# An audio tower on one core: a linear attention block, an iterated inverse and eight experts, with the expert stream and its end reordered and the gram products on four tiles

**Trace summary.** One profiled execution on the slowest core, in us unless ns is written; L12 is line 12 of the kernel. 1 busy time (PEld: TensorE's weight loads), 2 busy tenths in 40 slices (PEclk: granted clock), 3 DMA queues, 4 the chain that ended last, 5 costly groups with the idle time before them and its releaser, 6 DMA issues. The chain is left out here.

```text
span 661.7 us, 40356 instructions
## 1 busy us (share of the span) xinstructions
PE 598.0 (90%) x17421; PEld 487.7 (74%) x17421; DVE 383.1 (58%) x1100; ACT 368.8 (56%) x718; POOL 312.1 (47%) x448
## 2 busy tenths in 40 slices
PE   1899999999799998998999999999999999888775
PEld 1688888887476766987887887887887888656554
DVE  4455565554365584586378587677776874522222
ACT  1355555553667375477378577677677673332332
POOL 2766666772367366356257366456556542000000
PEclk9999999999899798799699999999999999999999
DMA  2500000000000000011011111011110110000000
GB/s 60 142 16 13 11 11 19 1 2 2 3 1 3 3 0 3 28 40 34 21 51 32 32 32 52 24 41 33 43 40 29 36 43 3 12 1 12 1 13 11
DMA packets 23363, 15.74 MB, mean 24 GB/s; under 512 B 2796, under 2 KB 22788, under 8 KB 23300
## 3 DMA queue, kind: packets, MB, share of 16 engines
q1 hardware_dynamic: 21476, 12.27, 6.6%
q0 software_dynamic: 672, 2.12, 1.1%
q10 hardware_dynamic: 1152, 0.53, 0.3%
HBM read 13.44 MB, written 1.48 MB: 23 GB/s over the span
## 5 line engine op out<-in xcount | busy, mean ns | idle before, releaser
L451 POOL TENSOR_TENSOR T<-Q,W 128x368 f32<-128x368 f32 x192 | 182.5, 967 | 172.0 <-issue 149.4
L594 ACT ACTIVATE Q<-P 64x368 f32<-64x368 f32 x384 | 195.3, 508 | 92.3 <-DVE P L806 83.7
L938 PEld LDWEIGHTS bank<-P 46*46 46x46 f32 x6144 | 158.7, 124 | 41.0 <-issue 33.8
L938 PE MATMUL bank<-P 46*46 46x46 f32 x6144 | 173.1, 211 | 11.3 <-issue 4.4
L938 PE MATMUL bank<-W 46*46 46x46 f32 x6144 | 171.6, 211 | 1.7 <-issue 1.7
L938 PEld LDWEIGHTS bank<-W 46*46 46x46 f32 x6144 | 155.3, 125 | 1.4 <-issue 1.3
L796 DVE SCALAR_TENSOR_TENSOR W<-Q,bank 128x368 f32<-128x368 f32 x192 | 101.9, 531 | 29.8 <-PE bank L938 23.2
L629 ACT ACTIVATE hT<-bank,b_sb 128x360 f32<-128x360 f32 x128 | 69.6, 559 | 71.3 <-PE bank L938 68.8
L806 DVE SCALAR_TENSOR_TENSOR P<-T,bank 128x368 f32<-128x368 f32 x160 | 85.1, 532 | 37.2 <-PE bank L938 34.2
L904 DVE SCALAR_TENSOR_TENSOR acc<-bank,wt,acc 120x128 f32<-120x128 f32 x144 | 41.6, 344 | 55.6 <-PE bank L938 55.6
L938 PEld LDWEIGHTS bank<-w_sb,hT 128*128 128x128 f32 x348 | 41.0, 191 | 31.6 <-issue 31.3
(11 more groups left out here) (131 smaller groups left out, 779.8 us busy)
## 6 DMA issues: line engine op xcount, KB each, us to landing
w2c<-in_L_ffn_w SPq DMA_DIRECT2D x35, 128.0 KB
w1c<-in_L_ffn_w SPq DMA_DIRECT2D x35, 128.0 KB, 2.0
w_sb<-in_L_ffn_w POOLq DMA_DIRECT2D x2, 1024.0 KB, 7.4
pat<-in_x SPq DMA_DIRECT2D x24, 60.0 KB
out<-outb SPq DMA_DIRECT2D x24, 60.0 KB
wqkv_sb<-in_L_attn_w_qkv ACTq DMA_DIRECT2D x1, 192.0 KB, 2.8
band<-scratch SPq DMA_DIRECT2D x2, 66.1 KB
cn<-in_consts ACTq DMA_DIRECT2D x1, 72.0 KB, 2.1
```

The costliest lines, as they stand in the source:

```text
L451: pool.tensor_tensor(out=T[g], in0=Q[g], in1=W[g], op=ALU.add).then_inc(s_t[g], 1)
L594: ins = act.activation(Q[g][to, :, :], P[g][fro, :, :], ACT.Copy, scale=T_IN)
L938: return pe.matmul(out, lhsT, rhs, start=start, stop=stop, skip_group_check=True)
```

**Starting point.**

- median of 3 runs: 657.82 us (656.82 to 659.13)
- the profiled execution: 663.52 us, span 661.7 us
- mean granted TensorE clock: 0.966
- busy, share of the span: TensorE 90%, weight loads 74%, VectorE 58%, ScalarE 56%, GpSimd 47%
- stage A: to about 161 us
- between the stages: 161 to 168 us
- iteration, 8 blocks: 168 to 553 us
- tail: 553 to 662 us

**Reference program.**

```
h = patches(x) @ W + b                                     # 45 patches of 128 per sequence
n = layernorm(layernorm(h)) * gamma + beta, padded to 64 rows
q, k, v = split(n @ w_qkv)                                 # 8 heads of 16
a2 = softmax(q_l @ k_l.T)                                  # per sequence and head
z = pinv(a2), 6 steps:  xz = a2 @ z
      z = 0.25 * z @ (13 I - xz @ (15 I - xz @ (7 I - xz)))  # start: a2.T / (largest row sum * largest column sum, over all)
h = h + layernorm(h) + (attn1 @ (z @ (attn3 @ v)) + conv(v)) @ w_out + b_out
x2 = layernorm(h)
weights = softmax over the 2 largest of x2 @ gate_w + gate_b
out = h + sum over 8 experts e of weights[e] * (relu(x2 @ w1[e] + b1[e]) @ w2[e] + b2[e])
```

**Modification.**

- Stage A: the products of the odd slots go to the other two tiles of the array (upper to lower, lower to upper) and into bank 1, those of the even slots stay. `gram_out` becomes three instructions: 128 partitions x 248 elements from bank 7, and twice 64 x 248 from bank 1, with the halves swapped back. `products` raises its semaphore twice. The patch embedding moves from bank 1 to bank 2.
- Between the stages: the four memsets of VectorE are gone; TensorE waits for ScalarE's last evacuations.
- The expert stream begins one block (6 steps) earlier, with 6 steps that compute on zeros (`IDLE`): `xnT` has a zeroed block in place 0, `hT` is zeroed, ScalarE and VectorE skip these steps. So the loop over blocks 3 to 7 becomes a loop over blocks 1 to 7, and the code for blocks 1 and 2 is gone. The real expert steps stay where they were, at steps 12 to 75. SyncE fetches 42 and 42 weight tiles of 128 KB instead of 35 and 35.
- The tail: up of step `i` stands before down of step `i - 1`; `relus` and `mix` change their half-steps with it, and `xn_here` of the last block stands after the `relus`.

The core of the diff:

```diff
-BEGIN = 2 * ITERS
-LOOPED = (BLOCKS - 2) * ITERS
+IDLE = ITERS
+BEGIN = ITERS
+TAIL = BLOCKS * ITERS
+LOOPED = TAIL - BEGIN
...
             def gram_out(i):
-                act.wait_ge(s_g, i + 1)
-                act.activation(rows3(gram, i, SL), bank[7][:, 0:SL * NY].rearrange("p (s n) -> p s n", s=SL),
-                               ACT.Copy).then_inc(s_gram, 1)
+                act.wait_ge(s_g, 2 * i + 2)
+                to = rows3(gram, i, SL).rearrange("p (s a) n -> p s a n", a=2)
+                act.activation(to[:, :, 0, :], bank[7][:, 0:SL // 2 * NY].rearrange("p (s n) -> p s n", n=NY),
+                               ACT.Copy).then_inc(s_gram, 1)
+                for here, there in swaps:
+                    act.activation(to[here, :, 1, :], bank[1][there, 0:SL // 2 * NY].rearrange("p (s n) -> p s n", n=NY),
+                                   ACT.Copy).then_inc(s_gram, 1)
...
-                wait_apart(pe, met, (s_xte, i + 1), (s_vx, i + 1), (s_gram, i))
+                wait_apart(pe, met, (s_xte, i + 1), (s_vx, i + 1), (s_gram, 3 * i))
                 for s in range(SL):
-                    ins = pair(bank[7], s * NY, XT[b][:, s, DH:NY], XT[b][:, s, 0:NY])
-                ins.then_inc(s_g, 1)
+                    c = slice(s // 2 * NY, s // 2 * NY + NY)
+                    for a, (lo, hi) in enumerate(halves):
+                        to = halves[1 - a] if s % 2 else halves[a]
+                        ins = mm((bank[1] if s % 2 else bank[7])[to[0]:to[1], c], XT[b][lo:hi, s, DH:NY],
+                                 XT[b][lo:hi, s, 0:NY])
+                    if s >= SL - 2:
+                        ins.then_inc(s_g, 1)
...
-            dve.wait_ge(s_vals, BLOCKS)
-            dve.wait_ge(s_qk, 3 * BLOCKS)
-            dve.wait_ge(s_xt, BLOCKS * GR)
-            for g in range(NG):
-                dve.memset(bank[g][:, :], 0.0).then_inc(s_psum, 1)
...
-            pe.wait_ge(s_psum, 8 + NG)
+            pe.wait_ge(s_vals, BLOCKS)
+            pe.wait_ge(s_qk, 3 * BLOCKS)
+            pe.wait_ge(s_gram, 3 * BLOCKS * GR)
...
-            with pe.Fori(3, BLOCKS) as blk:
+            with pe.Fori(1, BLOCKS) as blk:
                 i = blk * ITERS
                 even(i, blk)
-                down_here(i - BEGIN - 1)
+                down_here(i - BEGIN)
...
-            for i in range(BLOCKS * ITERS, BEGIN + STEPS + 1):
+            for i in range(TAIL, BEGIN + IDLE + STEPS + 1):
                 c, k = turned_of(i // ITERS), i % ITERS
-                for j in range(2):
-                    m = expert_step(i - 1 + j)
-                    if m is not None:
-                        (up_there if j else down_there)(m)
-                    if c is not None:
-                        pieces(c, k, j)
+                if expert_step(i) is not None:
+                    up_there(expert_step(i))
+                if c is not None:
+                    pieces(c, k, 0)
+                down_there(expert_step(i - 1))
+                if c is not None:
+                    pieces(c, k, 1)
```

More of the change, by code:

```diff
@@ L323, in store, with up_weights, down_weights @@
                     sp.dma_start(dst, outb[:, t, :]).then_inc(s_out, 16)
[L325 to L340, removed]
+            def up_weights(q):
+                wait(sp, s_up, 2 * q)
+                sp.dma_start(w1c[:, :], w1[real(q)[1], :, :]).then_inc(s_wup, 16)
+            def down_weights(q):
+                wait(sp, s_dn, q + 1)
+                sp.dma_start(w2c[:, :, :], w2[real(q)[1], :, :].rearrange("(c f) h -> f c h", c=2)).then_inc(s_wdn, 16)
+            sp.dma_start(w2c[:, :, :], w2[real(-1)[1], :, :].rearrange("(c f) h -> f c h", c=2)).then_inc(s_wdn, 16)
+            for q in range(LOOPED):
+                up_weights(q)
+                if q < LOOPED - 1:
+                    down_weights(q)
+                if q - IDLE > EXPERTS and real(q)[1] == 1:
+                    store(real(q)[0] - 1)
+            for blk in range(real(LOOPED - 2)[0], BLOCKS):
                 store(blk)
@@ L621, in attention_rows, with relus @@
                                ACT.Copy).then_inc(s_OT, 1)
-            def relus(m):
-                e = m % EXPERTS
-                b = m % 2 if m >= LOOPED else 0
+            def relus(q):
+                e = real(q)[1]
+                b = (q - LOOPED + 1) % 2 if q >= LOOPED else 0
                 for f in range(2):
-                    act.wait_ge(s_up, 2 * m + f + 1)
-                    wait(act, s_dn, m if m <= LOOPED else m - 1)
+                    act.wait_ge(s_up, 2 * q + f + 1)
+                    act.wait_ge(s_dn, q if q > LOOPED else q + 1)
                     act.activation(hT[:, b, f, 0:BT], bank[5 + f][:, 0:BT], ACT.Relu,
@@ L641, in _ @@
                 for j in range(POINTS):
-                    if c is not None and j == 6:
+                    if c is not None and j == 6 and blk < BLOCKS:
                         xn_here(c)
@@ L647, in _ @@
                             scaled(step[0], step[1], g)
-                        m = expert_step(blk * ITERS + j // 2)
-                        if n == 1 and m is not None and j % 2:
-                            relus(m)
+                        i = blk * ITERS + j // 2
+                        if n == 1 and expert_step(i) is not None and j % 2 == (i < TAIL):
+                            relus(expert_step(i))
                     if c is not None:
@@ L914, in _ @@
                             (second_half if step[2] else first_half)(step[0], step[1], g)
-                    m = expert_step(blk * ITERS + j // 2 - 1)
-                    if m is not None and j % 2 == 0:
-                        mix(m)
+                    i = blk * ITERS + j // 2
+                    if expert_step(i - 1) is not None and j % 2 == (i >= TAIL):
+                        mix(expert_step(i - 1))
                     if c is not None:
```

97 lines of the change are left out of this document (39 added, 58 removed).

**Estimate beforehand.** TensorE's own work bounds expert blocks, with first-entry stalls; a ring of waits bounds the tail. Stage A 6.4, memsets 1.4, expert stream 5.9 and tail 17.1 sum to 30.8 us: median 657.8 becomes 627.0 us, range 616 to 638.

**After the run.** Change in run time: -3.9%.

The changed kernel takes **632.76 us** (median of 4 runs, 631.40 to 634.98) against 658.48 us of the kernel before beside it (4 runs, 656.82 to 661.69): ratio 0.9607, interval 0.956 to 0.9654. Run once more later, 6 runs against 11 of the kernel before beside it, it gave 631.57 against 660.00 us, ratio 0.9571 (0.9527 to 0.9615). The forecast was 627.0 us, the range 616 to 638, faster with a chance of 0.95.

A forecast was written before the change was run, and what follows sets the result against it.

The forecast's parts named there:

- Stage A, six steady blocks: Stage A: four-tile products and their evacuations gain 0.74 us a block, 4.4 us over six blocks.
- the two gaps: Stage A: TensorE gaps, some 0.4 us before the turn in place 1, another before the projections in place 2.
- takes 0.34 and four times 0.41: Stage A, last block: having no roots, it gains 2.0 us from faster products.
- In stage A TensorE has no gap: Stage A before the change: TensorE never idles; 0.44 us of slack before the turn of place 1's `X`.
- the first rival: Stage A: three evacuations delay `XT` in every group, 0.45 us more against 0.41 less, no gain; 633.4 us, chance 0.13.
- TensorE turns and scores between them: Stage A: argument that in the plain places ScalarE's added evacuations do not hold TensorE up.
- the scale hangs on it: Between the stages: the scale waits for VectorE, in memsets until 162.11 though the last column sums are there at 160.58.
- so nothing hides this: Between the stages: TensorE waits 2.01 us there, so removing the memsets gains 1.4 us.
- the slower rival: Expert stream: every pass of the new loop is a first pass, 7.1 us each in passes 2 to 7; 669.6 us, chance 0.04.
- the first pass: Expert stream: TensorE's first entry into code stalls, then runs at 1.2 GHz; costs 7.1 us, making block 1 54.4 us.
- Its own signs of being wrong: Block 1 far from 54 us, clock under 1.00 in a later pass or stage A, or TensorE waiting for ScalarE there.
- Nothing in the sum depends on that: Whole kernel: the profiled execution, 5.7 us above the median, does not affect the 30.8 us gain subtracted from the median.

The follow-up runs named there:

- best: Changed kernel with the largest over partitions on TensorE instead of GpSimd, and the first step of blocks 1 to 7 in the inner loop: 632.62 us, ratio 0.9587.
- stream: Kernel before with only the expert stream changed (stage A, memsets and tail as before): 655.14 us, ratio 0.9916.
- memsets: Changed kernel with four VectorE memsets put back at their old place and TensorE waiting for them: 633.29 us, ratio 0.9594.
- both: Changed kernel with the largest over partitions on TensorE instead of GpSimd, and TensorE's iteration loops written out: 717.90 us, ratio 1.081.
- the first four experiments: Kernel before with stage A and no memsets, tail, or expert stream changed alone: 657.06, 644.24, 655.14 us; changed kernel with memsets put back: 633.29 us.
- tail: Kernel before with the new order of the tail alone: 644.24 us, ratio 0.9743.

**Why the prediction was right or wrong.**

**Stage A, six steady blocks: right.** Predicted 4.4 us. From the turn of place 1's `X` in block 1 to that in block 7 the two traces gain 4.7 us (50.03 to 152.30 before, 51.72 to 149.26 after), with the products 0.58 us apart and the two gaps where they were said to be. That is 18 ns an instruction. By the rule of about 25 ns that the prediction cites from the Trainium skill (TensorE: Matmul & The Clock Gate, "Back-to-back issue gap") it would have been 0.80 us; the rows disagree, here too.

**Stage A, the last block: wrong.** The step by which it "takes 0.34 and four times 0.41" failed. From that turn in block 7 to the last column sums 0.3 us are lost instead. "In stage A TensorE has no gap" did not hold for this block even before: TensorE stood 0.71 us there for `XT`. The groups follow each other with little between, ScalarE's three evacuations (1.15 us) stand ahead of `XT`, and TensorE waits 1.46 us. It is the first rival's mechanism, at the place where the argument against it ("TensorE turns and scores between them") does not hold.

**Stage A, the first block: not foreseen, and seen without the change too.** By the turn named above, in block 1, the changed kernel is 1.7 us behind (51.72 for 50.03). The windows from 30 to 45 us, before, after, and in the kernel best:

```profile
30.00:45.00 15.00, 15.00 (x242) 12.45 (x238) 8.15 (x21) 7.57 (x15) 10.92 (x22) 0.89 0.15 42
```

```profile
30.00:45.00 15.00, 14.74 (x186) 11.19 (x178) 7.09 (x16) 7.86 (x19) 9.71 (x18) 0.67 0.12 32
```

```profile
30.00:45.00 15.00, 14.84 (x288) 12.63 (x287) 8.49 (x26) 9.78 (x22) 11.31 (x24) 1.00 0.17 46
```

The granted clock there is 0.89, 0.67 and 1.00: TensorE was partly or not at all at 1.2 GHz. The kernel stream, whose stage A is the old one, has 0.66, so a long stretch at 1.2 GHz does not need the new products. In the eleven traces where TensorE waited 0.86 us for GpSimd's first `X` at 27 to 28 us the clock fell behind it; in the three where it did not wait there (memsets, both, best) it stayed at 1.00. No experiment was made on that wait, so what decides it stays open.

**The memsets: wrong**, 0 for 1.4 us. The steps "the scale hangs on it" and "so nothing hides this" took VectorE for the last to be ready. GpSimd was: its reduction started 3.6 us behind `den` (162.82 to 166.44), and the 5.85 us ahead of its reduction were in the trace of before, under "issue", unread.

**The expert stream: right in sign and place, the size of one term off.** The blocks 2 and 3 are 47.3 us, the slower rival is excluded, and block 1 has one stall. The mis-sized term is the first pass: it cost 4.1 us in one trace of the changed kernel and 5.7 in the other, 4.1 to 6.6 in the seven traces with this loop, not 7.1. The amount of code does not explain that: 6 and 5 packets came in the blocks at 255.30 and 309.39, and 5 in block 1 of the changed kernel. The stretch at 1.2 GHz differs: 13.7 us in each of those two blocks, 6.8 and 10.2 in block 1 of the two traces.

**The tail: right, a little small.** 21 x (3.49 - 2.63) = 18.1 us in place of 17.1, plus 0.5. The step is down 1.42 (571.64 to 573.06) and up 1.21 (573.06 to 574.27), so up is shorter than the 1.28 I took, and TensorE's own work is the bound. The pieces' steps, counted as nothing, still hold the longest wait of the tail's first half, 1.46 us for the gate's chain over four engines.

**Its own signs of being wrong.** Block 1, 51.35 us, is under the 54 but has its one stall; no later pass has a clock under 1.00. Two signs did show. A clock under 1.00 stands in stage A, as it did in the trace of the kernel before (0.89). And TensorE waits for ScalarE in the last block.

**The median.** The sum was 30.8, the profiles differ by 30.9, but the medians by 25.7 and on the second chip by 28.4. "Nothing in the sum depends on that" was wrong: the profiled execution of before, 663.52 us at a mean clock of 0.966, was at the slow end of its spread, so a difference between two profiles could not be taken from the median. Which stretches are shorter in its faster executions no trace shows: the three traces with the old stream (clocks 0.964 to 0.968) all have the blocks 2 and 3 at 108.4 to 108.8 us. On one chip the kernel before ran from 654.85 us at clock 0.990 to 664.19 at 0.966. The first was at half clock for 2 x (1 - 0.990) of the time, about 13 us, the second for 45 us: 32 us more at 1.2 GHz go with 9.3 us. On the chip of the first four experiments the rate was lower: 662.91 us at 0.969 and 658.51 at 0.989, 26 us more with 4.4 us. The four runs of the kernel tail had clocks of 0.964 to 0.974 where those of before beside them had 0.969 to 0.989; the difference of the medians, 0.9705 and 0.977, is 8 us at 1.2 GHz, and by these two rates an estimated 1.4 to 2.4 us of its missing 3. No run tried that by itself.

**What to carry to other kernels.**

A sum can come out right with wrong terms; compare stretch by stretch, and price from several executions what varies between them. Before crediting an earlier operand, read when the consumer's engine itself is able to start: an "issue" wait in front of it says that it is not waiting for you. And for an engine with thousands of small instructions, code met for the first time is a cost of its own: count the instruction packets, keep the passes in a loop, but weigh a branch in every step against the code it saves.

**What the runs showed of the hardware.**

- Straight code on TensorE was slower than the loop by 91.5 us over eight blocks, 0.88 us for each further packet on the instruction queue (130 against 26), though the matmuls and their order were the same. In the loop's later passes no such packet came.
- GpSimd's reduction over the partitions, 0.37 us by its row, kept GpSimd from starting for 5.60 to 5.85 us ahead of it, whether its operand came 0.9 or 2.2 us after the previous instruction, and held the next instruction 6.7 to 7.2 us behind it; with the reduction gone, that instruction waited for its operand alone.
- On four tiles 32 instructions of 62 columns go in 0.58 us, 18 ns each, and nothing in the rows suggests a floor above that.
- The granted clock of the same stage A differed between traces (0.66 to 1.00 from 30 to 45 us). For the kernel before on one chip, mean clocks of 0.990 and 0.966 went with 654.85 and 664.19 us.
